# An adaptive-layer-norm attention block: layer-norm scaling moved between engines, an earlier reload, values by fours for longer

## The edit

Five things are changed. In the first batch, the odd rows of the scaling are done by ScalarE and all remainders by VectorE (GpSimd did the odd ones); the order of the rotations and of the v weights' remainders on GpSimd changes with it. In the second batch ScalarE scales each turned half straight from its bank. The reload of `hT_hi` and `hT_lo` is by halves, the first as soon as half of the last chain is done. The values go by fours up to half period 29. The first two pieces of `wo` are loaded into `rope_cos` and `rope_sin`. The last of the diff's parts, in the feed-forward stage, waits for the halves of `h2` one by one.

```diff
-FOURS = range(11, PAIRS - 4)
+FOURS = range(11, PAIRS - 2)
...
-        wo_raw = [x_next[:, :], h_pair[:, :, :].rearrange("p a n -> p (a n)")]
+        wo_raw = [rope_cos[:, :], rope_sin[:, :]]
...
-                pe.wait_ge(h2_hi_ok, 2 * i + 2)
-                pe.wait_ge(h2_lo_ok, 2 * i + 2)
...
+                        if c == 0 and kt % 4 == 0:
+                            pe.wait_ge(h2_hi_ok, 2 * i + kt // 4 + 1)
+                            pe.wait_ge(h2_lo_ok, 2 * i + kt // 4 + 1)
...
-            def load_next_hT(c):
+            def load_next_hT(c, half):
                 sp.wait_ge(h_st, 2 * 16 * 2 * NT)
-                sp.wait_ge(proj_mm, 6 * G - 1 + c)
+                if half:
+                    sp.wait_ge(proj_mm, 6 * G - 1 + c)
+                else:
+                    sp.wait_ge(half_mm, c + 1)
...
                 if u == PAIRS - 4:
-                    sp.wait_ge(proj_mm, 6 * (T - 1) + 4)
-                    for k in range(4, KT):
+                    sp.wait_ge(rope_mul, 4 * T)
+                    sp.wait_ge(rope_sin_ok, 4 * T)
+                    for k in (0, 1, *range(4, KT)):
                         load_wo(k)
...
+                if u == 2 * G - 4:
+                    load_next_hT(0, 0)
...
+                    if t == G - 1 and n >= 4 and m == 3 * KT // 2 - 1:
+                        mm.then_inc(half_mm, 1)
...
-                act.copy(h_next, bank).then_inc(h_cp[half], 1)
+                for j in range(4):
+                    at, cols = B * (4 * half + j) + 1, slice(j * P, (j + 1) * P)
+                    o = act.activation(h_next[:, cols], bank[:, cols], ACT.Identity, bias=shift_a[:, at:at + 1],
+                                       scale=scale_a[:, at:at + 1])
+                o.then_inc(h_mod[half], 1)
...
+            for c in range(2):
+                for kt in range(0, KT, 2):
+                    ln_mod(c, kt + 1)
+                    ln_round(c, kt)
+                    ln_round(c, kt + 1)
+                if c == 0:
+                    mod_out(4)
+            round_rot(0, 0)
             for half in range(2):
                 split_v(0, half)
...
+                    if (u, i) == (2 * G - 4, NU - 2):
+                        load_next_hT(0, 0)
+                    if (u, i) == (2 * G - 3, 0):
+                        load_next_hT(0, 1)
+                    if (u, i) == (2 * G - 3, 4):
+                        for half in range(2):
+                            load_next_hT(1, half)
...
-            def next_mod(tt, half):
...
+            pairs = [(c, kt) for c in range(2) for kt in range(0, KT, 2)]
+            ln_mod(*pairs[0])
+            for j, (c, kt) in enumerate(pairs):
+                if j + 1 < len(pairs):
+                    ln_mod(*pairs[j + 1])
+                ln_rest(c, kt)
+                ln_rest(c, kt + 1)
+                if (c, kt) == (1, 2):
+                    rope_products(0, 0)
...
+            for n in range(4):
+                rest_qk(0, n)
             for n in range(2):
-                rest_qk(0, n)
-            for kt in range(1, KT, 2):
-                ln_rest(0, kt)
...
+                rope_total(0, n)
+                rest_rot(0, n)
             for half in range(2):
                 rest_v(0, half)
```

More of the change, by code:

```diff
@@ L419, in adaln_block @@
         ln_hi = sem("ln_hi")
-        h_ok = sem("h_ok")
+        h_even = sem("h_even")
+        h_odd = sem("h_odd")
+        first_lo = sem("first_lo")
         ln_lo = sem("ln_lo")
-        ln_lo_even = sem("ln_lo_even")
-        h_cp = [sem("h_cp0"), sem("h_cp1")]
         h_mod = [sem("h_mod0"), sem("h_mod1")]
@@ L438, in adaln_block @@
         proj_mm = sem("proj_mm")
+        half_mm = sem("half_mm")
         rope_mul = sem("rope_mul")
@@ L609, in load_ga @@
         def load_ga(sp):
-            sp.wait_ge(wo_lo_ok, 2)
             sp.wait_ge(gate_st, 16)
@@ L1004, in store_next @@
             def store_next(tt, half):
-                sp.wait_ge(ln_lo, NT + 2 * tt + half + 1)
+                sp.wait_ge(ln_lo, 2 * tt + half + 1)
                 for a, part in enumerate((h_next_hi, h_next)):
@@ L1086, in _ @@
             stack(1, 0)
-            def load_next_hT(c):
+            def load_next_hT(c, half):
                 sp.wait_ge(h_st, 2 * 16 * 2 * NT)
-                sp.wait_ge(proj_mm, 6 * G - 1 + c)
-                for half in range(2):
-                    sp.dma_start(hT_lo[:, 4 * half:4 * half + 4, c * BANK:(c + 1) * BANK].bitcast(F32), h_dram[1].rearrange(
-                        "(k p) t -> p k t", p=P)[:, 4 * half:4 * half + 4, c * BANK:(c + 1) * BANK]).then_inc(hT_ld[c][half], 16)
+                if half:
+                    sp.wait_ge(proj_mm, 6 * G - 1 + c)
+                else:
+                    sp.wait_ge(half_mm, c + 1)
+                sp.dma_start(hT_lo[:, 4 * half:4 * half + 4, c * BANK:(c + 1) * BANK].bitcast(F32), h_dram[1].rearrange(
+                    "(k p) t -> p k t", p=P)[:, 4 * half:4 * half + 4, c * BANK:(c + 1) * BANK]).then_inc(hT_ld[c][half], 16)
             def load_wo(k):
@@ L1114, in _ @@
                 if u == 2 * G - 3:
-                    load_next_hT(0)
+                    load_next_hT(0, 1)
                 if p and t + 2 < T:
@@ L1121, in _ @@
                     store_attn(2 * u - 1)
[L1122 to L1125, removed]
                 if u == PAIRS - 2:
@@ L1136, in _ @@
                 if u == 2 * G - 3:
-                    load_next_hT(1)
+                    for half in range(2):
+                        load_next_hT(1, half)
                 if u == PAIRS - 3:
-                    sp.wait_ge(rope_mul, 4 * T)
+                    sp.wait_ge(wo_lo_ok, 1)
                     load_a(sp, 0)
@@ L1265, in chain @@
                         pe.wait_ge(ln_hi, KT * c + kt + 1)
[L1266 to L1269, removed]
+                        pe.wait_ge(first_lo, KT * c + kt + 1)
                     w = (w_hi, w_hi, w_lo)[way]
@@ L1400, in _ @@
                     if part and part[2] == 0 and i in (0, 8) and 0 <= u - LN_U - (i == 0) < NT:
-                        pe.wait_ge(h_cp[0 if i else 1], u - LN_U + (i > 0))
+                        pe.wait_ge(h_mod[0 if i else 1], u - LN_U + (i > 0))
                     for a, k in enumerate(ks):
@@ L1455, in ln_out, with ln_mod @@
                          ln_bank[tt % 2][1].rearrange("p (k t) -> p k t", k=4)).then_inc(ln_tt[1], 1)
+            def ln_mod(c, kt):
+                if kt == 1:
+                    act.wait_ge(mcol, 1)
+                    for half in range(2):
+                        act.wait_ge(ln_tt[half], 4 * (c + 1))
+                part = xT[:, kt, c * BANK:(c + 1) * BANK]
+                act.activation(part, part, ACT.Identity, bias=shift_a[:, B * kt:B * kt + 1],
+                               scale=scale_a[:, B * kt:B * kt + 1]).then_inc(h_odd, 1)
             def ln_round(c, kt):
-                act.wait_ge(h_ok, KT * c + kt + 1)
+                act.wait_ge(h_odd if kt % 2 else h_even, KT // 2 * c + kt // 2 + 1)
                 cols = slice(c * BANK, (c + 1) * BANK)
@@ L1581, in pv_out, with load_next_hT @@
                 act.copy(attn_sb[:, x % 2, :], ps_pv[:, 0:BANK // 2]).then_inc(at_ok, 1)
-            def load_next_hT(c):
+            def load_next_hT(c, half):
                 act.wait_ge(h_st, 2 * 16 * 2 * NT)
[L1586 to L1589, removed]
+                if half:
+                    act.wait_ge(proj_mm, 6 * G - 1 + c)
+                else:
+                    act.wait_ge(half_mm, c + 1)
+                act.dma_start(hT_hi[:, 4 * half:4 * half + 4, c * BANK:(c + 1) * BANK].bitcast(F32), h_dram[0].rearrange(
+                    "(k p) t -> p k t", p=P)[:, 4 * half:4 * half + 4, c * BANK:(c + 1) * BANK]).then_inc(hT_ld[c][half], 16)
             for k in range(FIRST_MOD):
@@ L1600, in _ @@
                         rope_table(q)
-            for kt in range(KT):
-                ln_round(0, kt)
             for n in range(2, 4):
                 split_qk(0, n)
[L1605 to L1608, removed]
+            for c in range(2):
[6 more added lines that the diff above has]
+            round_rot(0, 0)
             for half in range(2):
                 split_v(0, half)
-            round_rot(0, 0)
+            mod_out(5)
             round_rot(0, 1)
-            mod_out(6)
             for n in range(2):
                 split_qk(1, n)
+            mod_out(6)
+            round_rot(0, 2)
             mod_out(7)
-            round_rot(0, 2)
             round_rot(0, 3)
@@ L1657, in _ @@
                     softmax_exp(u, i)
-                    if u == 2 * G - 3 and i in (0, 4):
-                        load_next_hT(i // 4)
+                    if (u, i) == (2 * G - 4, NU - 2):
+                        load_next_hT(0, 0)
+                    if (u, i) == (2 * G - 3, 0):
+                        load_next_hT(0, 1)
+                    if (u, i) == (2 * G - 3, 4):
+                        for half in range(2):
```

(18 more changed lines are left out.)

## The computation

```python
mod = (silu(c) @ wmod)                       # sa, ca, ga, sb, cb, gb
h = layernorm(x) * (1 + ca) + sa
q, k, v = h @ wq, h @ wk, h @ wv             # q, k rotated
out = softmax(causal(q @ k.T / sqrt(32))) @ v
x = x + ga * (out @ wo)
h = layernorm(x) * (1 + cb) + sb
base = h @ W_base.T + b_base
moe = sum over experts of gate * ((h @ A.T) @ B.T) * 2
return x + gb * (base + moe)
```

## The kernel as it stood

| what | value |
|---|---|
| median of three runs | 1649.58 us (1647.54 to 1650.38) |
| profiled execution's own time | 1646.6 us |
| its span | 1644.5 us |
| mean granted TensorE clock | 0.98 |
| TensorE, ScalarE, VectorE, GpSimd busy | 95%, 62%, 59%, 38% of the span |
| from 200 to 560 us, TensorE waited for row maxima of VectorE (L1799) | 6.5 us, 8 times |
| from 586.63 us, the load of `hT_lo` from `h_scratch` on the chain that ended last | 9.94 us |

### Profiler output for the unedited kernel

The page is one execution under the profiler, slowest core; times in us unless marked ns, Lnnn a source line. Parts: engine busy times, 40 slices in busy tenths (PEclk is TensorE's granted clock), DMA queues, the critical chain, the costliest instruction groups (busy, mean ns, idle before and its releaser), DMA issues.

```text
span 1644.5 us, 29435 instructions
## 1 busy us (share of the span) xinstructions
PE 1569.2 (95%) x9530; PEld 1187.6 (72%) x9530; DVE 964.9 (59%) x2932; ACT 1024.1 (62%) x2662; POOL 616.9 (38%) x485
## 2 busy tenths in 40 slices
PE   5889999999999989999999999998989999999996
PEld 2556767667677767777777777775668888888885
DVE  5627577677765756566657567565653535353533
ACT  2337888989889978899899899888520101010100
POOL 3533253443534424234234244237114343333332
PEclk9999999999999999999999999996989999999998
DMA  9673444445443384333333333354332121212110
GB/s 350 229 256 82 108 99 126 110 110 146 113 123 79 81 270 98 76 92 77 92 80 87 91 75 82 86 156 135 84 98 72 43 76 39 77 40 77 38 64 26
DMA packets 172035, 174.43 MB, mean 106 GB/s; under 512 B 21045, under 2 KB 120677, under 8 KB 171897
## 3 DMA queue, kind: packets, MB, share of 16 engines
q1 hardware_dynamic: 169784, 168.54, 36.5%
q10 hardware_dynamic: 2112, 4.19, 0.8%
HBM read 96.65 MB, written 25.18 MB: 74 GB/s over the span
## 4 chain that ended last, share of the span: by engine, by line
PE 79%; DVE 6%; ACT 5%; issue 4%; DMA 4%; POOL 1%; SPq 1%; ACTq 0%; DVEq 0%
PE ps_s L1272 13%; PE ps_qkv L1272 13%; PE ps_s L719 11%; PE ps_pv L1341 9%; PE ps_s L1314 8%; PE ps_t L1283 7%; PE ps_qkv L691 5%; PE ps_s L691 5%; PE ps_s L721 1%; ACT probsT L1568 1%; ACT rows_sb L1532 1%; DMA x_start<-in_L_attn_x_dram 1%; DVE rows_sb L1799 1%; PE ps_s L1185 1%; PE ps_t L704 1%
## 5 line engine op out<-in xcount | busy, mean ns | idle before, releaser
L1532 ACT ACTIVATE rows_sb<-rows_sb,bias_m 128x640 f32<-128x640 f32 (+7 forms) x512 | 396.1, 774 | 12.5
L1799 DVE CUSTOM_DVE_ANT_0 rows_sb<-ps_t,mask 128x512 f32<-128x512 f32 (+3 forms) x512 | 296.8, 586 | 168.9 <-PE ps_t L1283 156.4
L1283 PE MATMUL ps_t<-stk 96*128 96x512 f32 (+3 forms) x768 | 268.9, 352 | 10.5 <-DVE smax L1799 7.0
L1568 ACT ACTIVATE probsT<-ps_s 128x512 f32<-128x512 f32 (+1 forms) x504 | 251.8, 537 | 33.6 <-PE ps_s L1314 17.2
L1314 PE MATMUL ps_s<-stk 98*128 98x512 f32 (+3 forms) x768 | 224.8, 374 | 3.2 <-DMA stk<-m_rows 2.0
L1825 DVE TENSOR_TENSOR ps_s<-ps_s,mask_t 128x128 f32<-128x128 f32 (+1 forms) x384 | 120.5, 340 | 158.8 <-PE ps_s L1314 155.5
L1283 PEld LDWEIGHTS ps_t<-stk 96*128 96x128 f32 x768 | 146.5, 191 | 58.8 <-DVE smax L1799 12.2
L1314 PEld LDWEIGHTS ps_s<-stk 98*128 98x128 f32 x768 | 132.4, 192 | 71.8 <-issue 34.3
L1960 POOL TENSOR_TENSOR rope_b<-rope_b,rope_sin 128x512 f32<-128x512 f32 x64 | 82.9, 1295 | 263.0 <-DVE rope_b L1784 263.0
L1272 PE MATMUL ps_qkv<-hT_hi,w_hi 128*128 128x512 f32 x384 | 158.6, 413 | 7.8 <-DVE hT_lo L1759 3.8
L1799 DVE CUSTOM_DVE_ANT_0 rows_sb<-ps_t,mask,smax_part 128x128 f32<-128x128 f32 (+3 forms) x256 | 140.7, 550 | 41.5 <-PE ps_t L1283 13.9
(11 more groups left out here) (219 smaller groups left out, 3174.6 us busy)
## 6 DMA issues: line engine op xcount, KB each, us to landing
stk<-rot SPq DMA_DIRECT2D x384, 128.0 KB, 2.4
probsT<-in_L_wmod_dram SPq DMA_DIRECT2D x5, 2048.0 KB, 10.3
wm_one<-in_L_wmod_dram SPq DMA_DIRECT2D x5, 2048.0 KB, 14.2
w_raw<-in_L_attn_wq_dram SPq DMA_DIRECT2D x16, 512.0 KB, 4.0
w_raw<-in_L_attn_wk_dram SPq DMA_DIRECT2D x16, 512.0 KB, 4.7
w_raw<-in_L_attn_wv_dram SPq DMA_DIRECT2D x16, 512.0 KB, 4.1
attn_scratch<-attn_sb SPq DMA_DIRECT2D x128, 64.0 KB, 2.8
h_scratch<-h_pair SPq DMA_DIRECT2D x32, 256.0 KB, 2.9
```

What stands on the lines that cost most here:

```text
L1283: pe.matmul(bank[:, 0:c1 - c0], stk[0:3 * HD, u % 2, 0, qt // 4, h, qt % 4 * P:(qt % 4 + 1) * P], stk[0:3 * HD, u % 2, 1, part, h, 0:c1 - ...
L1532: act.activation(row, row, ACT.Exp, bias=bias_m[:, qt, h:h + 1], scale=SCALE, accum_out=sums[:, qt // 4, h, qt % 4:qt % 4 + 1]).then_inc(s ...
L1568: act.activation(probs[PROBS[w]][:, hs[0]:hs[-1] + 1, 0:n], s_bank[(NS * u + k) % 3][:, 0:len(hs) * n].rearrange("p (h n) -> p h n", h=len ...
L1799: dve.tensor_tensor_reduce(rows_sb[:, to, at + c0:at + c1], bank[:, 0:n], mask[:, BANK - n:BANK] if last else mask[:, 0:1].broadcast_to([P ...
```

## Forecast, written ahead of the run

TensorE was taken as the limit in most of the kernel. Reload 5.5, first stage 3.5, norms 3 and fours 1 us sum to 13 us off 1649.6, or 1636.6 us, range 1628 to 1645.

## On the chip

Run time went down by 1.5%.

The changed kernel takes 1621.38 us (median of five runs, 1619.58 to 1625.81); the kernel before took 1647.54 us beside it. The ratio is 0.9848 (95% interval 0.9829 to 0.9867): 25 us faster. The forecast was 1636.6 us, with a range of 1628 to 1645: the direction came, the size was twice the forecast.

What follows compares the result with a forecast made beforehand.

Steps and rivals of the forecast that it cites:

- The limit is TensorE: Most of the kernel: TensorE is busy nearly without a break, so time returns only where it stood still or ran slower.
- The norms of the second batch: Second batch's layer norm: VectorE loses 64 scalings of 340 ns, TensorE waited 6.5 us for row maxima; 3 us off.
- The first stage: First stage: GpSimd loses eight remainders, 10.7 us, in the rotation's way; transfers and buffers limit the gain to about 3.5 us.
- The reload: Change of batch: some 6.7 us lost; loading the first half earlier takes about half the transfer from the wait; 5.5 us off.
- The values by fours: Values by fours through half period 29: hardly change a stretch running at clock 0.50 for want of work; 1 us off.
- The way to a slower time: Norms and values: ScalarE falls behind by 10 us more, longer value bursts at half clock starve it; 1656 us; slower 0.05.

## Afterwards

### Why the prediction was right in direction and too small by half

The forecast was 13 us off, in four terms; 25 us came off. The main cause of the outcome is that VectorE no longer scales the second batch: TensorE had stood behind that work, and with this scaling put back on VectorE alone the kernel took 1629.6 us and not 1621.4. Between the traces before and after, 7.5 us came off in these norms and 6.7 us in the first stage, against 3 and 3.5 forecast. About 7 us more came off in stretches for which the forecast had no term, most of it within what they vary by from one kernel to another: as far as the runs show, that much is luck.

- **The limit is TensorE, and time comes back only where it stood still or ran at a lower clock.** Right. From 200 to 480 us TensorE was idle 7.4 us before and 0.7 us after. From 60 to 120 us it was idle 6.9 us before and 2.8 us after, and its clock, 0.95 and 0.96 before over the two later thirds, is 1.00 after.
- **The norms of the second batch, 3 us.** The mechanism was right and the term mis-sized: TensorE waited 6.5 us for the row maxima that VectorE makes, the forecast counted half of that for no stated reason, and all of it went. With the scaling put back on VectorE alone, half periods 2 to 11 took 313.1 us against 305.6. VectorE's time is at work and not only its being held up by GpSimd: in the kernel before, a group of four scalings of which none is stretched takes 1.11 us and stops TensorE for 0.48 us, one with a stretched scaling takes 1.79 us and stops it for 1.15 us, so about 3.8 of the 6.5 us are the bare scalings' and 2.7 us the stretching's. With scalings that nobody waits for added to the changed kernel in the same slots, TensorE stood still 20.6 us there and the kernel took 1655.7 us, more than the kernel before: the load alone is enough. There the groups of four take up to 3.4 us beside GpSimd, the stops up to 3.1 us, and behind them the clock fell, which cost another 11 us.
- **The first stage, 3.5 us.** The step that failed is the term's reason: the forecast counted GpSimd's eight remainders as what stood in the way of the rotation (10.7 us, from a row that shows four of the eight; the eight took 10.5 us), and TensorE's idle 4.5 us from 80 to 100 us as what it could give back, of which 3.1 us were a wait for a transfer of `wmod`. Put back on GpSimd alone, the remainders cost 1.4 us of start at most, and the kernel took 1623.8 us, which is not clear of the changed kernel's 1621.4. The scalings, to which the forecast gave no price, were worth more: with all sixteen on VectorE besides, the attention starts another 3.0 us later. The row that told it was at hand: one scaling had a median of 1509 ns and a minimum of 530. Order of time of the kernel before (two scalings in a row beside one remainder of GpSimd):

```profile
49.14 1.28 POOL L1924 TENSOR_TENSOR hT_lo<-xT,hT_hi 128x512 fp32r<-128x512 f32 x1 [2.22 <-ACT hT_hi L1460]
49.18 1.97 DVE L1753 TENSOR_SCALAR xT<-xT,scale_a,shift_a 128x512 f32<-128x512 f32 x2
```

  The pair takes 1.97 us: one scaling ends only about 0.3 us after GpSimd's instruction, the other takes its 0.53 us. The changed kernel has half as many on VectorE and, but for the first two, no GpSimd work beside them: 534 ns in the median. The last 2.3 of the 6.7 us are left for the order on GpSimd or the pairing, which were not separated.
- **The reload, 5.5 us.** Right in mechanism and about right in size. With the reload put back in one go the change of batch took 6 us more (42.5 against 36.3 us between two half periods' starts) and the clock fell to 0.50 again. Between the kernels before and after the stage shows 4.2 us.
- **The values by fours, 1 us.** The reason given, that a stretch which runs at clock 0.50 for want of work hardly changes, was wrong for the clock and nearly right for the time. Over the 27 us in which GpSimd splits `wo` the clock rose from 0.68 to 0.86, but half periods 28 and 29 became only 0.9 and 0.4 us shorter. With fours only to half period 27 the two took 0.9 and 1.3 us longer than in the changed kernel, and the whole 1626.3 us (ratio 0.9889 against 0.9848, 5 to 7 us); the rest of that lies in stretches with the same program in both. So the size stays open between 1 and 7 us. Why the clock is higher with fours is not shown.
- **No term for the rest.** From half period 14 to 28 the trace has 1.2 us less, in half period 30 3.0 us less (34.6 to 31.6) and from half period 31 to the end 3.0 us less (476.7 to 473.7). Half period 30 took 31.6 to 34.7 us in the seven kernels with the changed one's program there. With the wait for both halves of `h2` put back the end took 474.7 us, and other kernels with the changed wait needed 473.6 to 476.9. No cause for these 7 us is shown.
- **The way to a slower time, ScalarE falling behind.** It did not come: ScalarE was busy 151 of 160 us from 240 to 400 us, and TensorE was idle 0.35 us there. Four short activations in a row take 1.5 us and the copy took 0.58, so 0.9 us more per half against the 0.6 us forecast; over half periods 2 to 11 ScalarE was busy 11.7 us longer (287.1 against 275.4), close to the 10 us counted, and it had room for it.

The range of 1628 to 1645 missed 1621 for two reasons of about the same size. The norms and the first stage were short by 4.5 and 3.2 us, and some 7 us came in stretches without a term; only the reload erred the other way, by 1.3 us between the two traces.

### What to carry to other kernels

Where a row has a median far above its minimum for one shape, look in order of time at what the neighbour engine does in those instructions: part of their time is the neighbour's. If one engine waits once per round for a queue of short instructions on another, the stop is the queue's length less some slack, so read both from the trace: here groups of 1.11 and 1.79 us stopped TensorE for 0.48 and 1.15 us, a slack of 0.6 us, and taking the whole group away gave back the whole of the stops. A stop can also cost more than itself: six of eight stops of 2.0 to 3.1 us in the norms came with a lower clock, the stops of 1.15 us did not. And before a stretch's gain is put down to a change, look at how much the same stretch varies in kernels that did not change it.

### What the runs showed of the hardware

- VectorE's scaling from SBUF to SBUF (128x512, 0.53 us alone) took 1.51 us in the median in the kernel before, beside GpSimd's two-operand instructions of 1.29 us, and shorter ones (0.34 us alone) up to 1.45 us (32x128). VectorE's own two-operand remainders (0.68 us alone) took 1.77 us in the kernels before and after when they began while a GpSimd instruction of 1.5 or 1.6 us was running, and 0.69 us when they began first and overlapped the first 0.13 us of one. A scaling with its source in the bank stayed at 0.40 us in the middle of a GpSimd instruction.
- The granted clock of half period 29 was 0.73 and 0.78 in the two kernels with values by twos there, with TensorE busy 30.57 of 34 and 28.86 of 33 us, and 0.88 to 0.90 in the seven with fours, with it busy 26.36 to 27.02 of 32 to 33 us. The busy share is the higher one where the clock is lower, as the same products then take longer; it does not tell which kernel gives TensorE more to do.
- Half period 30 came out at a clock of 0.95 or of 0.80 to 0.86 in kernels that have the same program there, 32 us or 33 to 35 us long.
- While the second batch is reloaded, the copies into `stk` take three times as long to land, with a split reload or without: 7.7 us in the median from 560 to 610 us in the changed kernel, 7.3 us in the same stretch with the reload in one go, and 7.5 us from 574 to 624 us in the kernel before, against 2.4 us over the whole of either kernel. The longest stop that TensorE has left there, 1.6 us, is for such a copy.
